# One more projection unit staged through SBUF, and other places for the pieces of the softmax, the weight casts and the third projection

### What is the reference?

```python
q = hidden @ Wq + bq; k = hidden @ Wk + bk; v = hidden @ Wv + bv
q = _rope(q, pos);    k = _rope(k, pos)
qg = q.reshape(B, G, R, S, D)                      # G = 8 groups, R = 4 heads, D = 128
scores = jnp.einsum('bgrsd,bgtd->bgrst', qg, k) / jnp.sqrt(D)
scores = jnp.where(causal, scores, finfo.min)
ctx = jnp.einsum('bgrst,bgtd->bgrsd', softmax(scores), v)
attn = ctx.reshape(B, S, H * D) @ Wo + bo
...
x = x + attn(layernorm(x)) + ffn(layernorm(x))
```

### What was edited?

A third unit is staged in the second half of each group (c = 1): the first query unit, Q_UNIT, which ends in step 0 of every group. Its two swaps on ScalarE stand after place n, and GpSimd multiplies it by cos. The places of scores, row maxima, reciprocals, exponentials, normalisations, the third projection gap (FILL_C), its readers, and the weight casts (UNIT_AT, WO_AT) are changed; the last five steps of the last group, in which no or little projection is left, get rows of their own (12 to 16). After place n ScalarE has one more place: n+1 now stands before the unit of gap A is taken, n+2 between A and B, n+3 after B.

```diff
--- before.py
+++ after.py
@@ -52,24 +52,25 @@
 
 
 
-STAGED_UNITS = (K_UNIT, Q_UNIT + 1)
+STAGED_UNITS = ((K_UNIT, Q_UNIT + 1), (K_UNIT, Q_UNIT, Q_UNIT + 1))
 V_TURN_STEPS = (1, 5)
-ROWS_BLOCK = 2
 
 SPLIT_UNITS = {1: (0, 1), 2: (2, 3), 3: (4, 5)}
 SPLIT_WO = {0: ((0, 2), (0, 3)), 4: ((1, 0),), 5: ((1, 1),)}
 STAGED_LOADS = UNITS + R
 
 
-SCORE_AT = {1: (0, 0, 2, 2), 2: (0, 0, 1, 3), 3: (0, 0, 1, 3), 4: (0, 0, 3, 4), 5: (0, 0, 3, 6), 6: (0, 0, 2, 4), 7: (0, 0, 3, 5), 8: (0, 1, 4, 9)}
-MAX_AT = {1: (0, 0, 1, 1), 2: (0, 0, 2, 2), 3: (0, 0, 3, 3), 4: (1, 2, 3, 4), 5: (0, 2, 4, 5), 6: (1, 1, 3, 5), 7: (0, 2, 4, 6), 8: (3, 3, 5, 9)}
-INV_AT = {1: (2, 2, 2, 3), 2: (1, 2, 2, 4), 3: (0, 1, 4, 4), 4: (2, 3, 4, 4), 5: (3, 4, 5, 5), 6: (2, 5, 7, 7), 7: (3, 4, 8, 8), 8: (4, 4, 8, 9)}
-EXP_AT = {1: (1, 1, 1, 1), 2: (1, 1, 3, 3), 3: (1, 1, 4, 4), 4: (2, 3, 4, 6), 5: (3, 4, 6, 6), 6: (2, 3, 5, 6), 7: (2, 4, 6, 7), 8: (4, 4, 6, 9)}
-NORM_AT = {1: (1, 1, 1, 1), 2: (2, 3, 3, 3), 3: (3, 4, 4, 4), 4: (3, 4, 6, 6), 5: (4, 5, 6, 6), 6: (4, 7, 8, 8), 7: (5, 6, 7, 7), 8: (7, 7, 8, 10)}
-FILL_C_AT = {1: 0, 2: 1, 3: 1, 4: 2, 5: 0, 6: 2, 7: 2, 8: 0}
-TAKE_C_AT = {1: (0, 0), 2: (0, 1), 3: (2, 2), 4: (2, 2), 5: (0, 2), 6: (5, 5), 7: (3, 4), 8: (2, 4)}
-SWAP_AT = {1: (0, 0), 2: (0, 1), 3: (2, 2), 4: (1, 1), 5: (2, 3), 6: (1, 4), 7: (2, 4), 8: (1, 2)}
-COS_C_AT = {1: 0, 2: 0, 3: 2, 4: 2, 5: 4, 6: 2, 7: 4, 8: 2}
+SCORE_AT = {1: (0, 1, 2, 2), 2: (0, 0, 1, 3), 3: (0, 0, 1, 3), 4: (0, 0, 2, 4), 5: (0, 1, 3, 5), 6: (0, 0, 2, 4), 7: (0, 1, 2, 5), 8: (0, 4, 7, 8), 12: (0, 0, 2, 5), 13: (0, 0, 3, 6), 14: (0, 0, 2, 4), 15: (0, 2, 3, 5), 16: (0, 1, 4, 9)}
+MAX_AT = {1: (0, 1, 1, 1), 2: (0, 1, 2, 2), 3: (0, 0, 2, 4), 4: (0, 1, 3, 4), 5: (1, 2, 4, 5), 6: (1, 2, 3, 5), 7: (0, 3, 4, 6), 8: (1, 5, 8, 8), 12: (1, 2, 3, 4), 13: (0, 2, 4, 5), 14: (1, 1, 3, 5), 15: (2, 3, 4, 6), 16: (3, 3, 5, 9)}
+INV_AT = {1: (1, 2, 2, 2), 2: (1, 1, 3, 3), 3: (0, 1, 4, 4), 4: (2, 3, 5, 5), 5: (3, 4, 5, 6), 6: (3, 3, 3, 7), 7: (1, 5, 7, 7), 8: (3, 9, 9, 9), 12: (2, 3, 4, 4), 13: (3, 4, 5, 5), 14: (1, 3, 5, 7), 15: (3, 5, 6, 8), 16: (4, 4, 8, 9)}
+EXP_AT = {1: (1, 2, 2, 2), 2: (1, 1, 4, 4), 3: (1, 1, 4, 5), 4: (1, 2, 5, 7), 5: (3, 4, 5, 7), 6: (2, 3, 4, 6), 7: (1, 4, 6, 8), 8: (4, 7, 8, 9), 12: (2, 3, 4, 6), 13: (2, 4, 7, 8), 14: (1, 2, 5, 9), 15: (3, 4, 6, 8), 16: (4, 4, 6, 10)}
+NORM_AT = {1: (3, 3, 3, 3), 2: (2, 4, 5, 5), 3: (3, 3, 5, 5), 4: (3, 7, 7, 7), 5: (4, 6, 7, 7), 6: (5, 5, 8, 8), 7: (3, 7, 8, 9), 8: (4, 9, 11, 11), 12: (3, 4, 7, 7), 13: (4, 6, 8, 8), 14: (3, 5, 9, 9), 15: (5, 6, 10, 10), 16: (7, 7, 8, 11)}
+FILL_C_AT = {1: 0, 2: 1, 3: 1, 4: 1, 5: 0, 6: 4, 7: 0, 8: 0, 12: 1, 13: 3, 14: 2, 15: 4, 16: 0}
+TAKE_C_AT = {1: (0, 0), 2: (0, 0), 3: (2, 2), 4: (1, 2), 5: (1, 1), 6: (1, 4), 7: (1, 3), 8: (0, 1), 12: (0, 0), 13: (1, 2), 14: (1, 2), 15: (1, 1), 16: (2, 4)}
+SWAP_AT = {1: (0, 0), 2: (1, 1), 3: (0, 1), 4: (1, 2), 5: (4, 4), 6: (4, 4), 7: (1, 6), 8: (0, 3), 12: (1, 2), 13: (0, 3), 14: (0, 4), 15: (4, 5), 16: (1, 2)}
+COS_C_AT = {1: 0, 2: 0, 3: 2, 4: 3, 5: 2, 6: 0, 7: 6, 8: 0, 12: 3, 13: 3, 14: 2, 15: 1, 16: 2}
+UNIT_AT = {2: (0, 1), 3: (1, 4), 4: (0, 3)}
+WO_AT = {1: (0, 0), 5: (7,), 6: (6,)}
 
 
 
@@ -122,14 +123,14 @@
 def staged(it, gl, c, unit):
 
 
-    return unit in STAGED_UNITS and not is_ahead(it, gl, c)
+    return unit in STAGED_UNITS[c] and not is_ahead(it, gl, c)
 
 
 def staged_index(it, gl, c, unit):
 
-    half = len(STAGED_UNITS)
-    before = sum(u in STAGED_UNITS for u in range(unit))
-    return (it * PAIR + gl) * 2 * half + c * half + before - half
+    first, second = (len(units) for units in STAGED_UNITS)
+    before = sum(u in STAGED_UNITS[c] for u in range(unit))
+    return (it * PAIR + gl) * (first + second) + c * first + before - first
 
 
 def v_index(it, gl, c):
@@ -158,6 +159,12 @@
 def half_slot(gl, c):
 
     return 2 if c else gl % 2
+
+
+def plan(ls, final):
+
+    gl, i = divmod(ls, NT)
+    return i + 1 + (NT if final and gl == PAIR - 1 and i >= NT // 2 - 1 else 0)
 
 
 def wo_slot(gl, h):
@@ -492,7 +499,7 @@
                             split_wo(it, gl + dg, h)
                     job = ended_job(ls + 1, "C", final)
                     if job and job[2] != V_UNIT:
-                        rope(it, *job)
+                        rope(it, *job, cos=staged(it, *job))
                     if not in_final:
                         for u in SPLIT_UNITS.get(i, ()):
                             split_unit(it, gl + 1, u)
@@ -501,7 +508,7 @@
                     for gap in "AB":
                         job = ended_job(ls + 2, gap, final)
                         if job and job[2] != V_UNIT:
-                            rope(it, *job, cos=(gap == "B"))
+                            rope(it, *job, cos=staged(it, *job))
 
             with pool.Fori(0, PASSES - 1) as it:
                 one_pass(it, False)
@@ -628,15 +635,15 @@
             def one_pass(it, final):
                 for ls in range(STEPS):
                     gl, i = divmod(ls, NT)
-                    n = i + 1
+                    n, row = i + 1, plan(ls, final)
                     last_step = final and ls == STEPS - 1
 
                     def softmax_at(place):
                         for h in range(R):
-                            if EXP_AT[n][h] == place and not last_step:
+                            if EXP_AT[row][h] == place and not last_step:
                                 exp_head(it, ls + 1, h)
                         for h in range(R):
-                            if NORM_AT[n][h] == place and not last_step:
+                            if NORM_AT[row][h] == place and not last_step:
                                 normalise(it, ls + 1, h)
 
                     c_job = ended_job(ls + 1, "C", final)
@@ -648,11 +655,11 @@
                         act.activation(pT_hi[:, p % PT_SLOTS, :], turn_ps[(PRE_TURNS + u) % 2][:, :],
                                        ACT.Copy).then_inc(turn_hi, 1)
                         for part in range(2 if late_swap else 0):
-                            if t == SWAP_AT[n][part]:
+                            if t == SWAP_AT[row][part]:
                                 swap_staged(it, *late_swap, part)
-                        if c_job and t == TAKE_C_AT[n][0]:
+                        if c_job and t == TAKE_C_AT[row][0]:
                             take_job(it, *c_job, parts=(0,))
-                        if c_job and t == TAKE_C_AT[n][1] and c_job[2] != V_UNIT:
+                        if c_job and t == TAKE_C_AT[row][1] and c_job[2] != V_UNIT and not staged(it, *c_job):
                             take_job(it, *c_job, parts=(1,))
                         softmax_at(t)
                     v = v_turn(ls, final)
@@ -665,14 +672,18 @@
                         break
                     a_job, b_job = ended_job(ls + 2, "A", final), ended_job(ls + 2, "B", final)
                     softmax_at(n)
+                    if c_job and staged(it, *c_job):
+                        for part in range(2):
+                            swap_staged(it, *c_job, part)
+                    softmax_at(n + 1)
                     if a_job:
                         take_job(it, *a_job)
-                    softmax_at(n + 1)
+                    softmax_at(n + 2)
                     if b_job:
                         if b_job[2] == K_UNIT:
                             act.wait_ge(biases_set, it * PAIR + b_job[0] + 1)
                         take_job(it, *b_job)
-                    softmax_at(n + 2)
+                    softmax_at(n + 3)
 
             with act.Fori(0, PASSES - 1) as it:
                 one_pass(it, False)
@@ -891,16 +902,16 @@
                 dve.wait_ge(out_projected, it * STEPS + ls + 1)
                 dve.tensor_tensor(acc[:, i, :], ctx_ps[:, :], acc[:, i, :], ALU.add).then_inc(acc_added, 1)
 
-            def next_weights(it, ls, t, in_final):
+            def weights_at(it, ls, place, in_final):
 
                 gl, i = divmod(ls, NT)
                 for n, u in enumerate(SPLIT_UNITS.get(i, ()) if not in_final else ()):
-                    if t == (1, i)[n]:
+                    if place == UNIT_AT[i + 1][n]:
 
                         dve.wait_ge(projected, job_index(it, gl, 1, u) + 1)
                         unit_hi(it, gl + 1, u)
-                for dg, h in SPLIT_WO.get(i, ()):
-                    if t == min(i, ROWS_BLOCK) and not (in_final and dg):
+                for n, (dg, h) in enumerate(SPLIT_WO.get(i, ())):
+                    if place == WO_AT[i + 1][n] and not (in_final and dg):
 
                         if not (isinstance(it, int) and it == 0 and ls == 0):
                             dve.wait_ge(out_projected, it * STEPS + ls)
@@ -909,17 +920,18 @@
             def one_pass(it, final):
                 for ls in range(STEPS):
                     gl, i = divmod(ls, NT)
-                    n = i + 1
+                    n, row = i + 1, plan(ls, final)
```

(12 more changed lines are left out.)

### What did one profiled run look like?

The page is one execution under the profiler, slowest core; times in us unless marked ns, Lnnn a source line. Parts: engine busy times, 40 slices in busy tenths (PEclk is TensorE's granted clock), DMA queues, the critical chain, the costliest instruction groups (busy, mean ns, idle before and its releaser), DMA issues.

```text
span 1065.8 us, 16815 instructions
## 1 busy us (share of the span) xinstructions
PE 1025.1 (96%) x5272; PEld 843.3 (79%) x5272; DVE 677.1 (64%) x1414; ACT 730.2 (69%) x1367; POOL 555.0 (52%) x442
## 2 busy tenths in 40 slices
PE   6789999999999999999999999999999999999997
PEld 5668888788877888788887888878888788777775
DVE  7957666566646666576655765656665666656674
ACT  3447677677766778577775767757776677857764
POOL 3868544483537726385435854458353773646000
PEclk9999999999999999999999999999999999999999
DMA  5111100011001100011000110001000110000000
GB/s 190 40 40 33 38 11 1 21 41 31 10 2 41 40 11 11 11 31 40 11 10 23 30 41 11 1 21 40 30 11 1 41 40 11 11 1 21 21 20 20
DMA packets 33676, 28.20 MB, mean 26 GB/s; under 512 B 1840, under 2 KB 26928, under 8 KB 33584
## 3 DMA queue, kind: packets, MB, share of 16 engines
q1 hardware_dynamic: 32336, 25.43, 8.1%
q10 hardware_dynamic: 1248, 1.62, 0.4%
HBM read 24.95 MB, written 2.10 MB: 25 GB/s over the span
## 4 chain that ended last, share of the span: by engine, by line
PE 88%; DVE 6%; ACT 4%; issue 2%; DMA 0%; ACTq 0%; DVEq 0%
PE turn L1130 11%; PE proj L988 8%; PE proj L990 8%; PE proj L989 7%; PE score L1016 6%; PE ctx L1160 6%; PE score L1018 6%; PE score L1017 6%; PE ctx L1164 6%; PE ctx L960 6%; PE ctx L1162 6%; PE ctx L961 5%; PE ctx L962 5%; DVE pT_lo L685 1%; ACT pT_hi L648 1%
## 5 line engine op out<-in xcount | busy, mean ns | idle before, releaser
L685 DVE TENSOR_TENSOR pT_lo<-turn,pT_hi 128x512 fp32r<-128x512 f32 x288 | 195.3, 686 | 172.9 <-ACT pT_hi L648 172.9
L648 ACT ACTIVATE pT_hi<-turn 128x512 fp32r<-128x512 f32 x288 | 167.1, 594 | 124.6 <-PE turn L1130 123.2
L707 DVE TENSOR_REDUCE neg_max<-score 128x1 f32<-128x128 f32 (+7 forms) x256 | 194.0, 758 | 8.7
L988 PE MATMUL proj<-xT_hi,w_hi 128*128 128x512 f32 x372 | 150.6, 405 | 11.8 <-DVE straight L695 8.2
L436 POOL TENSOR_TENSOR straight<-straight,cos_sb 128x512 f32<-128x512 f32 x30 | 39.6, 1320 | 214.0 <-ACT rot L542 214.0
L990 PE MATMUL proj<-xT_hi,w_lo 128*128 128x512 f32 x372 | 145.6, 391 | 0.0
L989 PE MATMUL proj<-xT_lo,w_hi 128*128 128x512 f32 x372 | 145.3, 391 | 0.0
L1016 PE MATMUL score<-kT_hi,qT_hi 128*128 128x512 f32 (+2 forms) x384 | 137.1, 357 | 2.2 <-POOL qT_lo L447 1.9
L549 ACT ACTIVATE probs_odd<-score,neg_max 128x256 f32<-128x256 f32 (+3 forms) x128 | 101.7, 795 | 47.1 <-DVE neg_max L707 45.3
L1160 PE MATMUL ctx<-pT_hi,v_hi 128*128 128x512 f32 x288 | 130.3, 452 | 2.2 <-DVE pT_lo L685 0.3
L1018 PE MATMUL score<-kT_hi,qT_lo 128*128 128x512 f32 (+2 forms) x384 | 131.4, 342 | 0.0
(11 more groups left out here) (99 smaller groups left out, 2100.9 us busy)
## 6 DMA issues: line engine op xcount, KB each, us to landing
stage<-wq SPq DMA_DIRECT2D x32, 256.0 KB, 2.8
stage<-wo SPq DMA_DIRECT2D x32, 256.0 KB, 2.6
acc<-x SPq DMA_DIRECT2D x4, 512.0 KB, 6.4
stage<-wk SPq DMA_DIRECT2D x8, 256.0 KB, 2.6
stage<-wv SPq DMA_DIRECT2D x8, 256.0 KB, 3.0
out<-acc SPq DMA_DIRECT2D x8, 256.0 KB, 2.0
cos_sb<-cos_t ACTq DMA_DIRECT2D x1, 512.0 KB, 5.4
sin_sb<-sin_t ACTq DMA_DIRECT2D x1, 512.0 KB, 6.2
```

The lines of the kernel that those rows point to most:

```text
L648: act.activation(pT_hi[:, p % PT_SLOTS, :], turn_ps[(PRE_TURNS + u) % 2][:, :], ACT.Copy).then_inc(turn_hi, 1)
L685: return dve.tensor_tensor(out_lo, src_ps, hi.bitcast(F32), ALU.subtract)
L707: dve.tensor_reduce(neg_max[:, h:h + 1], o, AX.X, ALU.max, negate=True).then_inc(max_done, 1)
L988: pe.matmul(o[:, :], w_hi[:, unit, k, :], xT_hi[:, k, cols], start=(k == 0), stop=False)
```

### How fast was the old version?

| | |
|---|---|
| time, median of 3 runs | 1070.37 us (1067.67 to 1070.39) |
| the profiled execution | 1067.64 us, span 1065.8 us |
| PE busy | 1025.1 us, 96% |
| DVE / ACT / POOL busy | 64% / 69% / 52% |
| granted TensorE clock, mean | 0.998 |
| DMA | mean 26 GB/s |

### Did it help?

New time over old: 1.0026, so close to no change.

The changed kernel takes 1072.66 us (median of 11), the kernel before 1068.44 us (median of 11 taken beside it): a ratio of 1.0026, 95% interval 1.0014 to 1.0038. (The two medians alone would give 1.0039.) It is slower by a quarter of a per cent or a little more. The forecast was 1059.5 us.

What follows compares the result with a forecast made beforehand. The prediction took TensorE, busy 96% of the span, to bound the kernel. Its terms, 9 - 1 + 2 + 1 = 11 us off 1070.4 us, gave a forecast of 1059.5 us, with a range from 1052 to 1068 us.

Steps and rivals of the forecast that it cites:

- the wait for the bank: Step 0 of every group: TensorE idles 1.13 us until VectorE has read proj; removing this was to save 9 us.
- TensorE bounds the kernel, and its idle time is what can be won: Whole kernel: TensorE is busy 96% of the span at full granted clock; almost all left to win is its idle time.
- A projection waits 1.1 us in each step 0 for VectorE to have read the bank, and staging takes the wait away: Step 0 of each group: one ScalarE copy of 0.69 us frees the bank near 323.1 us, before TensorE needs it.
- The removed waits are 9 us saved, less 1 for more work elsewhere: Step 0 over eight groups: 1.1 us a group, 9 us saved, with 1 us taken off for added ScalarE and GpSimd work.
- ScalarE has 0.69 us more work and should not end last: Each step 0: ScalarE gets 0.69 us more work, GpSimd 1.3 us more; neither should end last; 1 us taken off.
- The rows of their own in the last group bring 2 us: Last group: six waits for ctx_lo cost 5.9 us; separate rows put some scores there, priced at 2 us saved.
- The other moved places bring 0 to 5 us: Other changed places: short hidden restarts of the matmul stream after a wait; 0 to 5 us saved, 1 the likeliest.
- The strongest way to the other side: Later normalisations hold up turns 0.3 us in 64 steps, 19 us, ending about 1078 us; slower by over 0.3%: 0.10.

### Why was the prediction wrong?

Two things made the outcome. The gain that was forecast did not come, because in step 0 the wait for the bank was replaced by a wait of nearly the same size; and a new loss came at the edges of the loop over the passes. The first is the larger part of the distance between forecast and result (8 us forecast for step 0), the second turned the result into a slowdown.

The main cause of the slowdown is a read that moved on ScalarE in step 7, the last step of a group, and with it the loop branch of TensorE. In the changed kernel ScalarE reads the V unit (the projection that gives v) out of PSUM behind two exponentials and a normalisation, where only a normalisation stood ahead of it before. TensorE's last wait of a loop trip is for that read, so its sequencer reaches the loop branch later. The branch takes 3.5 to 3.7 us when it is taken, and the matmuls still queued cover only 1.9 us of it instead of 3.2 us. TensorE stands idle for 2.04 and 2.12 us instead of 0.62 and 0.57 us, and in the changed kernel's trace the clock then ran at 1.2 GHz for one stretch behind each gap. The two steps behind the loop edges take 5.41 us more, of 6.1 us more in the profiled span. With the read put ahead of the second exponential and the normalisation and nothing else in the changed kernel touched, the kernel took 1068.73 us, a ratio of 1.0001 (0.9992 to 1.0010) to the kernel before instead of 1.0026. With the read alone put late in the kernel before, the ratio was 1.0052 (1.0039 to 1.0065).

Point by point, each step of the prediction in short:

- "TensorE bounds the kernel, and its idle time is what can be won": right as far as the runs show. The differences between two of the kernels that could be traced to a row were idle time or the clock.
- "A projection waits 1.1 us in each step 0 for VectorE to have read the bank, and staging takes the wait away": right. These waits, 8.2 us in eight, are gone from the trace after. A wait was 0.84 to 1.13 us, so the term was 8.2 us and not 9.
- "The removed waits are 9 us saved, less 1 for more work elsewhere": this is the step that failed. It held as the size that staging can give, but not with the places that came with it. ScalarE does the two swaps, 1.28 us, ahead of the second exponential, and the second score and maximum had been moved back, so that the fourth score waits 0.95 us for that exponential. Steps 0 in mid-span, away from the loop edges, gained 0.17 us each and not 1.1. With the staging and the new places of step 0 alone the kernel took 0.9986 (0.9976 to 0.9996) of the time before. With the second score, maximum and exponential and the weight casts of that step put back ahead it took 0.9903 (0.9884 to 0.9923), 1058.4 us, 9.6 us less than the kernel before on the same chip, which is the predicted size. The sum took a removed wait for a saved time, without asking in what order the same step's other chains end.
- "ScalarE has 0.69 us more work and should not end last": failed. The added work was 0.57 us (a copy of 0.69 and two swaps of 1.28 us for two reads of 1.40 us in all), but where it stands decided, not its amount: the swaps stand ahead of an exponential that a score needs.
- "The rows of their own in the last group bring 2 us": about right. The last five steps took 74.90 us, 76.41 us before, 1.5 us less, 1.4 of it in the first of the five, where two waits of turns for a normalisation, 0.56 us together, are gone. The named reason was not right: the waits for ctx_lo in the last group came to 6.4 us, 5.9 us before.
- "The other moved places bring 0 to 5 us": they came to 0.8 us less over steps 1 to 7, the last five included, with 5.4 us lost in steps 1 and 2 against 6.2 us won in steps 3 to 7. Without the last five steps, which are counted above, that is 0.7 us more and not 1 us less. In steps 1 and 2 the trace shows seven new waits of 0.5 to 0.6 us, of the output projection for ctx_lo (three) and of ctx for pT_lo (four), 4.2 us together. I did not test those apart.
- The strongest way to the other side was said to be later normalisations that hold up the turns. No such wait appears: turns waited 0.5 us in all for them, 1.2 us before. What did turn the result that way had been put at nothing in the sum, without a reason: the loop edge, where one loop trip ends and the next begins. The trace before has a row "turn <- issue", 1.2 us in 2 times, which I read as small, and not as the open end of a branch of 3.5 us that was mostly covered. It grew to 4.2 us.
- "1059.5 us": the sum also started from 1070.4 us, the median of three runs of the kernel before; the median of eleven is 1068.4 us.

The trace shows why "issue" can grow without any engine being slower: a taken branch of TensorE took 3.54 us, the one that falls through 0.08 us. The Trainium skill, on the page Runtime: NRT & Kernel Launch, in the section Instruction fetch mechanics, says that a taken branch whose target is outside the instructions at hand must have them fetched by DMA before execution goes on. The two durations agree with that; no run here shows the fetch itself. The Trainium skill's page Advanced Engine Details and Errata, section Control Flow Timing, gives about 108 ns for a compare-and-branch. The fall-through of 0.08 us is near it; the taken ones of 3.3 to 3.8 us are far from it, and the measurement decides.

What stays open: the half clock behind a gap. Gaps of 2.04, 2.12 and 2.47 us had it, one of 2.20 us, in the kernel before with the read put late, had not. So its share of the 5.41 us can differ from one execution to the next. The first 80 us differed by up to 2.4 us between the profiled executions, and by 1.5 us between two kernels with the same instructions there, so the cause of the changed kernel's +2.33 us in them stays open. No kernel was run with both losses mended, the early read of the V unit and the old order of step 0, on top of all the other new places.

### What carries over to other kernels?

- A removed wait is worth only the distance to the next chain of the same stage. List, for that stage, when each thing the bottleneck engine needs would be ready once the wait is gone, with the new order of the work, and count the smallest distance. Here three chains (exponential behind the swaps, wo_lo behind the casts, the bank) each cost 0.8 to 1.4 us in a step 0 when it ended last, and only with all three out of the way did the step fall from 10.8 to 9.6 us.
- Ahead of a loop's branch, look at the last wait of the bottleneck engine's sequencer: what it waits for must come early enough that the queued work covers the branch. Work that moves on another engine at the end of a loop's body moves the branch, too.

### What did the runs show of the hardware?

- A taken branch of TensorE's loop holds the sequencer for 3.3 to 3.8 us in all eight profiled kernels, a fall-through for 0.08 us. With 3.2 us of matmuls queued, 0.6 us of it is seen; with 1.9 us, 2.0 us.
- Behind idle gaps of TensorE of 2.04, 2.12 and 2.47 us, in a stream that had been dense before, the granted clock fell to 1.2 GHz for a few microseconds (a mean of 0.57 over 4 us behind each of the first two). Behind a gap of 2.20 us, and behind all other loop edges, with gaps of 0.36 to 1.11 us, it stayed at 2.4 GHz.
